# Gated cross-attention and SwiGLU block: opening order, weight scan and branch order moved

### Which function is being tuned?

```python
def _layernorm(x, axis=-1, eps=1e-05):
    m = jnp.mean(x, axis=axis, keepdims=True)
    v = jnp.var(x, axis=axis, keepdims=True)
    return (x - m) / jnp.sqrt(v + eps)
# attention: 16 heads of 32, rotary q and k, causal, padded keys out
q = (Q @ Wq.T).reshape(b, s, N_HEADS, HEAD_DIM)
k = (K @ Wk.T).reshape(b, s, N_HEADS, HEAD_DIM)
v = (V @ Wv.T).reshape(b, s, N_HEADS, HEAD_DIM)
scores = jnp.einsum('bnhd,bmhd->bhnm', q, k) / jnp.sqrt(jnp.float32(HEAD_DIM))
attn = jax.nn.softmax(scores, axis=-1)
out = jnp.einsum('bhnm,bmhd->bnhd', attn, v).reshape(b, s, d) @ Wo.T + bo
# feed-forward: int32 weights times 1/127, 512 -> 1536 -> 512
h = jax.nn.silu(gate) * up
# the whole
x = x + jnp.tanh(g_xattn[0]) * attention(_layernorm(x), ctx_1024, ctx_1024)
x = x + jnp.tanh(g_ffn[0]) * ffn(_layernorm(x))
```

### Which lines change?

The constants (identity, tables, gate, bias) are loaded behind the context, the first weight and the first x, and ScalarE's gate tanh and VectorE's scaling of the bias go behind their first weight work. The x of rows 0 and 1 is normalised by VectorE in place of GpSimd, and the statistics of row 1 are taken in the first step of row -1, no longer at the end of row -2. A weight piece is scanned in the third step of the following row, behind the mask of that step. The two-pass body stands first in program order; the three-pass body follows it.

```diff
--- before.py
+++ after.py
@@ -267,10 +267,11 @@
 
         @block.sync
         def _(sp):
-            for dst, src in ((identity, ident), (cos_sb, cos), (sin_sb, sin), (causal_sb, causal)):
-                sp.dma_start(dst[:], src).then_inc(consts_loaded, 16)
-            sp.dma_start(gate[:, :], g_xattn.to_broadcast([P, 1])).then_inc(consts_loaded, 16)
-            sp.dma_start(gate_bo[:, :], bo.to_broadcast([P, D])).then_inc(consts_loaded, 16)
+            def load_consts():
+                for dst, src in ((identity, ident), (cos_sb, cos), (sin_sb, sin), (causal_sb, causal)):
+                    sp.dma_start(dst[:], src).then_inc(consts_loaded, 16)
+                sp.dma_start(gate[:, :], g_xattn.to_broadcast([P, 1])).then_inc(consts_loaded, 16)
+                sp.dma_start(gate_bo[:, :], bo.to_broadcast([P, D])).then_inc(consts_loaded, 16)
 
             def load_weight(n):
                 if n >= 2:
@@ -356,9 +357,10 @@
                 store_x2(b + -1)
                 load_ctx(b + 3)
 
+            load_ctx(Batch(0))
             load_weight(0)
-            load_ctx(Batch(0))
             load_x(Batch(0))
+            load_consts()
             load_weight(1)
             load_weight(2)
             load_weight(3)
@@ -426,10 +428,13 @@
                                             ALU.subtract).then_inc(out_split, 1)
 
             def body(b):
-                for t in range(TT):
-                    normalise(b + 2, t)
+                if b.row >= 0:
+                    for t in range(TT):
+                        normalise(b + 2, t)
                 rope("k", b + 1, 0)
                 rope("k", b + 1, 1)
+                if b.row == -1:
+                    inverse_std(b + 2)
                 split_out(b + -1, 2)
                 rope("q", b + 1, 0)
                 split_out(b + -1, 3)
@@ -438,7 +443,8 @@
                 if not (b + 2).is_first:
                     split_ctx(b + 2)
                 split_out(b, 0)
-                inverse_std(b + 3)
+                if b.row > -2:
+                    inverse_std(b + 3)
                 split_out(b, 1)
 
             split_ctx(Batch(0))
@@ -452,8 +458,9 @@
 
         @block.scalar
         def _(act):
-            act.wait_ge(consts_loaded, 16 * CONSTS)
-            nc.scalar.activation(gate[:, :], gate[:, :], ACT.Tanh).then_inc(gate_ready, 1)
+            def gate_tanh():
+                act.wait_ge(consts_loaded, 16 * CONSTS)
+                nc.scalar.activation(gate[:, :], gate[:, :], ACT.Tanh).then_inc(gate_ready, 1)
 
             def round_weight(n):
                 name = list(weights)[n]
@@ -561,6 +568,7 @@
                                      ACT.Copy).then_inc(passage.x_rounded, 1)
 
             round_weight(0)
+            gate_tanh()
             round_weight(1)
             body(Batch(-2))
             round_weight(2)
@@ -571,8 +579,16 @@
 
         @block.vector
         def _(dve):
-            dve.wait_ge(gate_ready, 1)
-            nc.vector.tensor_scalar(gate_bo[:, :], gate_bo[:, :], gate[:, 0:1], None, ALU.mult).then_inc(gate_bo_ready, 2)
+            def scale_bo():
+                dve.wait_ge(gate_ready, 1)
+                nc.vector.tensor_scalar(gate_bo[:, :], gate_bo[:, :], gate[:, 0:1], None, ALU.mult).then_inc(gate_bo_ready, 2)
+
+            def normalise(b):
+
+                dve.wait_ge(rstd_ready, b.count(1, 1))
+                for t in range(TT):
+                    nc.vector.tensor_scalar(x_raw[:, t, :], x_raw[:, t, :], moments[:, t, 0:1], rstd[:, t:t + 1],
+                                            ALU.subtract, ALU.mult).then_inc(xn_ready, 1)
 
             def split_weight(n):
                 name = list(weights)[n]
@@ -737,10 +753,6 @@
 
             def body(b):
                 for s in range(H):
-                    if b.row == PIECES * HT and s == 9:
-                        mark_wide()
-                    elif 0 <= b.row < PIECES * HT and s == 9:
-                        scan_piece(b.row)
                     if b.row == B and s == 2:
                         normalise_opening()
                         flag_wide()
@@ -749,6 +761,10 @@
                             split_opening_x(u)
                     mask_scores(b, s)
                     copy_probt(*b.head(s - 2))
+                    if s == 2 and 1 <= b.row <= PIECES * HT:
+                        scan_piece(b.row - 1)
+                    if s == 2 and b.row == PIECES * HT + 1:
+                        mark_wide()
                     if s % HG == 0:
                         scale_out(*b.group(s // HG - 2))
                     if s % HG == 1:
@@ -772,23 +788,32 @@
                         round_ctx(b + 2)
                     if s in (11, 12):
                         add_residual(b + -1, s - 11)
-                        statistics(b + 3, s - 11)
+                        if b.row > -2:
+                            statistics(b + 3, s - 11)
+                    if b.row == -1 and s == 0:
+                        for t in range(TT):
+                            statistics(b + 2, t)
+                        variance(b + 2)
+                    if b.row == -1 and s == 4:
+                        normalise(b + 2)
                     if s == 13:
-                        variance(b + 3)
+                        if b.row > -2:
+                            variance(b + 3)
                         if b.row == B - 1:
                             opening_statistics()
                     if s == 15:
                         rope_cos("k", b + 2, 0)
                         rope_sine("k", b + 2, 0)
 
-            dve.wait_ge(consts_loaded, 16 * CONSTS)
             first = Batch(0)
             round_ctx(first)
             for t in range(TT):
                 statistics(first, t)
             variance(first)
             split_weight(0)
+            normalise(first)
             split_weight(1)
+            scale_bo()
             body(Batch(-2))
             split_weight(2)
             body(Batch(-1))
@@ -1297,10 +1322,10 @@
                 for k in (HT - 2, HT - 1):
                     down(Batch(B - 1), k, with_lo)
 
+            with pe.If(passage.any_wide < 1):
+                all_rows(False)
             with pe.If(passage.any_wide > 0):
                 all_rows(True)
-            with pe.If(passage.any_wide < 1):
-                all_rows(False)
 
 
 def tables():
```

### Where does the old version spend its time?

How to read it: one execution, slowest core, us unless ns; L and a number is a source line. 1 busy time by engine, 2 the same in 40 slices (tenths; PEclk the granted TensorE clock), 3 DMA queues, 4 the chain that set the end, 5 groups by cost and what they waited for, 6 DMA issues and landing times. The chain is left out here.

```text
span 2391.2 us, 51062 instructions
## 1 busy us (share of the span) xinstructions
PE 2317.6 (97%) x17666; PEld 2081.4 (87%) x17666; DVE 1469.2 (61%) x4653; ACT 1142.4 (48%) x3795; POOL 852.1 (36%) x839
## 2 busy tenths in 40 slices
PE   4999999999999999999978999999999999999999
PEld 4888888888888888888858999999999999999998
DVE  3677776776767767667647555555555555555554
ACT  2666666666666666666664222222222222222222
POOL 5667667676676676766620000000000000000000
PEclk9999999999999999999998999999999999999999
DMA  5888888988888888887754010000000001100100
GB/s 157 153 163 153 162 158 149 162 154 158 161 150 161 151 160 161 141 153 143 126 103 137 19 36 36 20 35 36 36 19 36 36 19 36 36 32 23 36 36 19
DMA packets 100290, 230.84 MB, mean 97 GB/s; under 512 B 16832, under 2 KB 21440, under 8 KB 99520
## 3 DMA queue, kind: packets, MB, share of 16 engines
q1 hardware_dynamic: 100032, 227.54, 47.2%
HBM read 94.31 MB, written 32.51 MB: 53 GB/s over the span
## 5 line engine op out<-in xcount | busy, mean ns | idle before, releaser
L1103 ACT ACTIVATE th<-gu_ps 128x256 f32<-128x256 f32 x384 | 148.2, 386 | 771.6 <-PE gu_ps L1255 771.6
L473 ACT ACTIVATE prob<-prob,neg_max 128x128 f32<-128x128 f32 (+1 forms) x1024 | 452.6, 446 | 32.7 <-DVE neg_max L654 32.4
L1182 DVE SCALAR_TENSOR_TENSOR silu<-th,gu_ps 128x256 f32<-128x256 f32 x384 | 161.8, 421 | 490.7 <-ACT th L1103 490.6
L1087 POOL TENSOR_TENSOR ffn_rstd<-ffn_var_eps,ffn_minus_half 128x2 f32<-128x2 f32 x31 | 21.4, 689 | 1064.5 <-DVE ffn_var_eps L1164 1064.5
L488 ACT ACTIVATE probt<-probt_ps 128x384 f32<-128x384 f32 x384 | 188.8, 492 | 346.2 <-PE probt_ps L921 343.8
L654 DVE CUSTOM_DVE_ANT_0 prob<-score_ps,mask_sb 128x128 f32<-128x128 f32 (+1 forms) x1024 | 319.4, 349 | 20.6 <-PE score_ps L906 19.4
L1267 PE MATMUL down_ps<-ffn_hi,hid_lo 128*128 128x512 f32 x768 | 304.3, 396 | 0.0
L1267 PE MATMUL down_ps<-ffn_hi,hid_hi 128*128 128x512 f32 x768 | 302.4, 394 | 0.9 <-DVE hid_lo L1195 0.9
L921 PE MATMUL probt_ps<-identity,prob 128*128 128x128 f32 x1536 | 261.8, 280 | 8.0 <-ACT probt L488 5.2
L1255 PE MATMUL gu_ps<-xnt_hi,ffn_hi 128*128 128x256 f32 x1536 | 250.7, 285 | 5.3 <-issue 5.3
L1255 PE MATMUL gu_ps<-xnt_lo,ffn_hi 128*128 128x256 f32 x1536 | 247.3, 283 | 3.8 <-issue 3.8
(11 more groups left out here) (113 smaller groups left out, 5692.4 us busy)
## 6 DMA issues: line engine op xcount, KB each, us to landing
k_stack<-kt_hi SPq DMA_DIRECT2D x256, 128.0 KB, 4.6
q_stack<-qt_hi SPq DMA_DIRECT2D x256, 128.0 KB, 6.1
w_stage<-in_ctx_t SPq DMA_DIRECT2D x32, 512.0 KB, 5.8
w_stage<-in_x SPq DMA_DIRECT2D x32, 512.0 KB, 6.9
k_stack<-kt_lo SPq DMA_DIRECT2D x128, 128.0 KB, 4.6
q_stack<-qt_lo SPq DMA_DIRECT2D x128, 128.0 KB, 6.8
x_res<-in_x SPq DMA_DIRECT2D x32, 512.0 KB, 7.1
out_y<-x_res SPq DMA_DIRECT2D x32, 512.0 KB, 2.6
```

The costliest lines, as they stand in the source:

```text
L473: last = nc.scalar.activation(prob[:, h % 4, lo:hi], prob[:, h % 4, lo:hi], ACT.Exp, bias=neg_max[:, h % 4, t:t + 1], scale=-1.0, accum_ou ...
L1087: nc.gpsimd.tensor_tensor(rstd[:, :], var_eps[:, :], minus_half[:, :], ALU.pow).then_inc(rstd_ready, 1)
L1103: nc.scalar.activation(th[:, k % 2, :], gu_ps[k % 3][:, 0:S], ACT.Tanh, scale=0.5 * DEQ).then_inc(tanh_done, 1)
L1182: nc.vector.scalar_tensor_tensor(silu2[:, k % 2, :], th[:, k % 2, :], 1.0, gu_ps[k % 3][:, 0:S], ALU.add, ALU.mult).then_inc(silu_done, 1)
```

### How fast was the old version?

| what | value |
|---|---|
| time, median of 3 runs | 2391.95 us (2387.97 to 2392.93) |
| profiled execution, its own time | 2392.97 us |
| its span in the profile | 2391.2 us |
| TensorE busy | 2317.6 us (97%) |
| VectorE, ScalarE, GpSimd busy | 61%, 48%, 36% |
| TensorE busy, 0 to 30 us | 3.79 us |
| TensorE busy, 30 to 60 us | 22.98 us |
| TensorE busy, 60 to 100 us | 36.45 us |
| TensorE busy, 200 to 300 us | 99.53 us |
| TensorE busy, 1200 to 1280 us | 59.80 us |
| scan of the weights, VectorE | 24 times, mean 0.94 us |

### What did the forecast say?

TensorE was taken to bound the kernel (99.5% busy mid-attention), so only its waits could shrink. Opening 6 + row 1's normalisation 1.5 + stage boundary 3, scan about 0, gave 10.5 us, or 2381.5 us, range 2375 to 2388.5.

### What happened to the run time?

The edit saved 0.83% of the run time.

| | before | after |
|---|---|---|
| time, median | 2391.97 us (2387.97 to 2392.93) | 2372.10 us (2367.34 to 2373.84) |
| ratio, after to before | | 0.9917, 95% interval 0.9898 to 0.9936 |
| span of the profiled execution | 2391.2 us | 2371.3 us |

The kernel is 19.9 us faster, and the spans of the two profiled executions differ by the same 19.9 us. The totals say little about the place: TensorE's busy time fell by 2.8 us only (2317.6 to 2314.8 us), so in the sum most of the gain is wait.

What follows compares the result with a forecast made beforehand.

Steps and rivals of the forecast that it cites:

- The scan, counted as about 0: Weight scan in the attention rows: it moves without new work, so about 0.
- The start of the first K projection: Opening: TensorE's K projection, at 28.16 us before, starts near 22 us, minus 6.
- the order of the loads: Opening: constants behind the first inputs land x about 3 us sooner; only 1 to 2 us counted.
- Row 1's preparation: Second GpSimd normalisation pair (5.95 us) leaves the queue; most of TensorE's 5.0 us context-split wait goes: minus 1.5 net.
- the two terms of the opening: Opening: K projection starting earlier, minus 6, and second normalisation pair off GpSimd's queue, minus 1.5 net.
- The boundary: Stage boundary: TensorE idles 5.29 and 3.77 us; without a long jump, minus 3 for part of gaps and lost clock.
- the first gap: Stage boundary: TensorE's 5.29 us of idle time, claimed to be mostly the stage's barrier.
- The way to the other side: Opening wait returns at row 1; end-of-program jump adds up to 5 us; worse scan place: 2397 us; chance of slower 0.04.
- The three terms of the forecast: Opening's K start 6, second normalisation pair 1.5 and stage boundary 3, summing to 10.5 us.
- the one that was set to zero: The weight scan's move in the attention rows, counted as about 0.

### Why the forecast direction was right and its size was wrong

The forecast was 2381.5 us (2375 to 2388.5), a gain of 10.5 us; the measured time is 2372.1 us, a gain of 19.9 us. The kernel is faster because TensorE, which bounds it, waits less in three places: the gain is 9.7 us in the opening (up to the store of row 0's attention result; 2.4 us of it are clock and not wait), 5.7 us in the rows that contain a scan of the weights, and 4.7 us where the feed-forward stage begins. Elsewhere the two traces run at the same pace (183.19 against 183.20 us for five rows without a scan, 1082.7 us for both from the first output store to the end).

- **The scan, counted as about 0, gives 5.7 us. This is the step that failed.** The argument was that a scan moved adds and removes no work. But what counted here was which of TensorE's inputs stood behind the scan in VectorE's order. Before, each scan (0.94 us) stood ahead of the mask of the tenth step; the exponentials and the score products of the next steps came late, and the weight loads of the scores waited 7.8 us between 90 and 1000 us. With the scan behind the mask these waits are gone. With it back ahead of the mask and all else changed, rows 0 to 24 took 892.8 us, as before the change (892.2), against 886.5 us changed; in the same tenth step but behind the mask they took 885.5 us. So the place before or behind the mask is the cause, and neither the step nor the row. With the scan behind the mask most rows take 36.9 us, as the rows without a scan do. The wait was there to be read before the change, but in the rows of the weight loads (7.8 us) far more than in those of the matmuls (1.4 us), and "99.5% busy" hid it. The Trainium skill says in "Perfetto Trace Analysis", Identifying the Most-Contended Engine, that matmul busy time is a poor measure of headroom and the weight loads' busy share a better one. The traces agree: between 90 and 1000 us the changed kernel got through 35 matmuls more (7448 to 7483, 0.5%), and while the matmuls' busy time rose by 1.8 us (901.7 to 903.5, 0.2%), the weight loads' rose by 4.7 us (783.4 to 788.2, 0.6%).
- **The start of the first K projection: forecast 6 us earlier, measured 7.8 us (28.16 to 20.32 us), and its terms were mis-sized.** I gave 4.7 us to VectorE's normalisation in place of GpSimd's and 1 to 2 us to the order of the loads. The loads were the term that was too small: I had x landing about 3 us sooner, and its statistics started 5.4 us sooner (13.84 to 8.49 us). With the new normalisation but the old order of loads K starts at 24.2 us, with the new order but GpSimd's normalisation at 20.8 us, with both at 20.3 us. So the new order of loads is worth 3.9 us beside VectorE's normalisation, and the two cures overlap: the normalisation is worth 3.9 us with the old order of loads (28.16 to 24.2 us, with the gate's work moved as well) and only 0.5 us with the new one. Once the inputs arrive early (statistics at 8.5 and not 13.8 us), the split of the second weight until 18.5 us and the split of x behind it set the start, and GpSimd's 4.1 us of normalising pass beside them. I had also said that the second weight would come little earlier; its rounding started 1.9 us earlier (14.34 against 16.26 us).
- **Row 1's preparation, forecast 1.5 us, gives 0.7 us, and the clock gives 2.4 us that were not forecast.** With row 1 prepared as before (statistics at the end of the row before, normalised by GpSimd), TensorE's wait for the context split is 4.9 us in place of 3.3 us, and the first score product comes 0.7 us later. The lead is 7.3 us at the first score product (62.14 to 54.89 us), near the 7.5 us that the two terms of the opening add up to, but that is luck: the first was too small by 1.8 us, and of the second nothing is left in that lead. At row 0's store it is 9.7 us. The 2.4 us gained in between are clock: the same 498 matmuls were busy for 64.13 us before, at a mean granted clock of 0.95, and for 60.97 us after, at 1.00, while the waits there grew by 0.7 us. Whether the earlier start spared TensorE that low stretch, or chance did, stays open: with the scan alone put behind the mask of its old step row 0 took 63.4 us from the first score to the store, with row 1 prepared as before 67.6 us.
- **The boundary: forecast 3 us, measured 4.7 us.** The cause was right, its parts were not. With the three-pass body alone put first again the gaps were 5.25 and 2.69 us, each with a load of instructions in it; changed, there is one gap of 2.79 us, in which the barrier ends and ScalarE rounds the first weights. I took the first gap for mostly barrier, and about half of it was the jump as well. Before the change the idle time was 5.29 and 3.77 us, so 6.3 us went in these gaps. I had also counted on clock won back behind them, and it was lost: from row 29's store to the first output store TensorE's idle time fell by 8.0 us, but the same 561 matmuls were busy for 84.47 us where they had been busy for 81.12 us, at a mean granted clock of 0.88 against 0.90, and 4.7 us are left. For the same reason the length of this stretch is no sure measure of the jump: the changed kernel and the five others with the two-pass body first took 94.97 to 100.91 us, the two with the jump 103.20 and 101.62 us. TensorE's idle time there separates them more widely, 14.0 to 17.4 us against 22.1 and 20.3 us.
- **The way to the other side did not come.** The jump over the three-pass body at the end of the program cost nothing that shows: from the last output addition's start to the span's end both kernels take about 4.5 us (2386.72 of 2391.2 and 2366.75 of 2371.3 us).

The three terms of the forecast came to 10.5 us; the opening and the boundary came out at 9.67 + 4.66 = 14.3 us, and the one that was set to zero added 5.66 us. Of the 9.4 us by which the gain exceeded the forecast, the scan is thus 5.7 us, the opening 2.2 us, about the size of what the clock gave there, and the boundary 1.7 us.

### What carries over to other kernels?

- Moving work on an engine with idle time is not free of effect: ask for each place what of the bound engine's inputs stands behind it in that engine's order. Here 0.94 us of side work ahead of the mask cost TensorE about 0.26 us a scan (5.7 us over 22 scans); behind the mask rows with it took 36.9 us like rows without it.
- Look for TensorE's waits in the rows of the weight loads too, and price a chain by what ends last once the change is in: of two cures for one chain, the second is worth only what the first leaves (3.9 us alone, 0.5 us as the second, for the normalisation here).
- Let the likely branch be the one that follows in program order: the jump over the other body cost 5.15 us of TensorE's idle time here.

### What did the runs show of the hardware?

A small GpSimd operation that starts beside VectorE's subtraction of two 2048-wide operands waits for it. The inverse deviation (128x2) in the changed kernel, durations as minimum, median and maximum in ns:

```profile
L391 POOL TENSOR_TENSOR rstd<-var_eps,minus_half x32: 706/710/2665, 10.3 to 1119.7; 128x2 f32<-128x2 f32 x32
```

Its median is 0.71 us, but it takes 2.67 us in the opening (2.66 or 2.67 us in all eight traces), from 10.34 to 13.01 us, beside the split of the first weight from 10.17 to 12.46 us; row 0's normalisation stands behind it. By the Trainium skill, "SBUF — State Buffer", SBUF: two separate sides, a VectorE operation with two SBUF inputs and a GpSimd operation that reads SBUF exclude each other for a whole instruction; the trace agrees, with the end 0.55 us behind the end of the split.

The low level of TensorE's clock (0.50 of the full, that is 1.2 GHz) can fall differently on the same order of work. In 1220 to 1240 us (us, TensorE busy, granted clock, share of DMA, GB/s) the changed kernel and the one with the scan alone put back, which is 8.6 us behind it there, read

```profile
1220.00:1240.00 20.00, 16.30 (x82) 0.66 0.01 1
```

```profile
1220.00:1240.00 20.00, 14.83 (x124) 1.00 0.01 4
```

Both have the same order of work around the boundary, and from row 29's store to the first output store they take 98.54 and 94.97 us, at a mean granted clock of 0.88 and 0.98 (as an estimate from these means, 23.6 and 3.8 us at the half level). TensorE is busy for 84.47 and 77.58 us there with the same 561 matmuls. In the changed kernel TensorE was busy 3.3 of 4 us from 1216 to 1220 us, at a granted clock of 1.00, and 2.4 of 4 us from 1220 to 1224 us, in which the clock fell (mean 0.82). Why one execution was spared stays open.
